# A recommender tower on one core: a third place for features, one products buffer, picks of the next step behind the first products, and one-hots made by ScalarE in step 0

**Trace summary.** How to read it: one execution, slowest core, us unless ns; L and a number is a source line. 1 busy time by engine, 2 the same in 40 slices (tenths; PEclk the granted TensorE clock), 3 DMA queues, 4 the chain that set the end, 5 groups by cost and what they waited for, 6 DMA issues and landing times.

```text
span 395.6 us, 7988 instructions
## 1 busy us (share of the span) xinstructions
PE 366.3 (93%) x3034; PEld 352.0 (89%) x3034; DVE 230.3 (58%) x707; ACT 159.8 (40%) x286; POOL 273.7 (69%) x293
## 2 busy tenths in 40 slices
PE   0879979999999989998999989999899999999986
PEld 0768869998999979998999979999899999999975
DVE  4799748950599018960499107970489505992120
ACT  2344243445423534345432534335333354225522
POOL 3777777777777777777777777777777777774020
PEclk9999999999999999999999999999999999999999
DMA  8996375634256343644255342643345342631220
GB/s 184 277 268 171 102 203 122 153 91 112 65 141 132 84 105 78 155 101 115 62 139 127 78 118 63 163 108 106 71 123 133 92 111 65 158 86 44 68 57 0
DMA packets 50073, 45.79 MB, mean 116 GB/s; under 512 B 30667, under 2 KB 41952, under 8 KB 50036
## 3 DMA queue, kind: packets, MB, share of 16 engines
q0 software_dynamic: 9152, 18.75, 19.6%
q1 hardware_dynamic: 29124, 16.18, 15.7%
q10 hardware_dynamic: 11760, 10.36, 11.0%
HBM read 39.27 MB, written 5.98 MB: 114 GB/s over the span
## 4 chain that ended last, share of the span: by engine, by line
POOL 43%; PE 39%; issue 14%; DMA 3%; ACT 1%; DVE 0%; POOLq 0%
POOL rows L315 43%; PE shared L626 14%; PE prods L709 11%; PE shared L660 4%; PE shared L638 4%; PE turned L693 3%; PE prods L638 1%; DMA rows<-in_tbl,gids 1%; DMA gids<-in_gather_ids 1%; PE shared L682 1%; DVE hid L552 0%; ACT hid L429 0%; ACT features L439 0%; ACT hid L423 0%; ACT hid L432 0%
## 5 line engine op out<-in xcount | busy, mean ns | idle before, releaser
L315 POOL DMA_INDIRECT rows<-in_tbl,gids x282 | 270.4, 959 | 90.4 <-issue 85.0
L568 DVE TENSOR_SCALAR onehot<-pids,row_id 125x256 fp32r<-125x256 int32 x552 | 172.0, 388 | 17.4 <-PE shared L626 12.6
L626 PE MATMUL shared<-onehot,halves 125*128 125x256 f32 x1152 | 151.6, 289 | 14.2 <-DVE halves L495 10.6
L626 PEld LDWEIGHTS shared<-onehot,halves 125*128 125x128 f32 x1152 | 143.5, 193 | 17.3 <-issue 11.2
L709 PEld LDWEIGHTS prods<-features 128*108 128x108 f32 x1024 | 100.2, 175 | 4.6 <-issue 2.9
L709 PE MATMUL prods<-features 128*108 128x108 f32 x1024 | 101.8, 259 | 1.7 <-ACT features L439 0.7
L451 ACT COPY products<-prods 108x864 f32<-108x864 f32 x64 | 56.2, 879 | 51.5 <-PE prods L709 51.5
L418 ACT COPY features<-shared 128x256 f32<-128x256 f32 x75 | 27.9, 373 | 114.3 <-PE shared L626 104.1
L548 DVE TENSOR_SCALAR hid<-hid,w_sb 128x256 f32<-128x256 f32 x8 | 3.2, 395 | 108.4 <-ACT hid L429 108.4
L693 PE MATMUL turned<-ident,rows 128*128 128x128 f32 x282 | 41.6, 275 | 9.0 <-DMA rows<-in_tbl,gids 8.7
L638 PE MATMUL shared<-x_half,w_half 128*128 128x256 f32 (+1 forms) x336 | 45.3, 287 | 0.0
(11 more groups left out here) (28 smaller groups left out, 82.1 us busy)
## 6 DMA issues: line engine op xcount, KB each, us to landing
pids<-in_pick_ids ACTq DMA_DIRECT2D x69, 128.0 KB
scratch<-products SPq DMA_DIRECT2D x62, 91.1 KB
rows<-in_tbl,gids POOLq DMA_INDIRECT x282
products<-in_tbl SPq DMA_DIRECT2D x10, 448.0 KB
x<-scratch SPq DMA_DIRECT2D x47, 52.0 KB
x<-in_bottom_t SPq DMA_DIRECT2D x8, 128.0 KB, 3.0
x<-scratch SPq DMA_DIRECT2D x47, 6.5 KB
hid<-in_w_pairs SPq DMA_DIRECT2D x3, 234.0 KB
```

What stands on the lines that cost most here:

```text
L315: pool.indirect_dma_start(rows[:, q % ROW_SLOTS, j * DIM:(j + 1) * DIM], None, tables[f][:, :], bass.IndirectOffsetOnAxis(ap=gids[:, s, t ...
L568: nc.vector.tensor_scalar(onehot[0:PICK_PART, w % ONEHOT_RING, :], ids[0:PICK_PART, :], row_id[0:PICK_PART, c:c + 1], None, ALU.is_equal). ...
L626: last = nc.tensor.matmul(dst, halves[0:PICK_PART, n, c, half, :], onehot[0:PICK_PART, (g * PICK_CHUNKS + c) % ONEHOT_RING, :], start=(hal ...
```

**Timings so far.**

| what | value |
|---|---|
| median of three runs | 396.25 us (396.2 to 397.3) |
| the profiled execution | 397.47 us, its span 395.6 us |
| PE (TensorE) busy | 366.3 us, 93% of the span |
| POOL (GpSimd) busy | 273.7 us, 69% |
| DVE (VectorE) busy | 230.3 us, 58% |
| ACT (ScalarE) busy | 159.8 us, 40% |
| chain of work that ended last | POOL 43%, PE 39%, issue 14%, DMA 3% |
| granted TensorE clock | full in every slice |

**Computes.**

```python
e = jnp.stack([tbl_0[ids[:, 0]], ..., tbl_26[ids[:, 26]]], axis=1)      # 2048 x 27 x 128
inter = jnp.einsum('bfd,bgd->bfg', e, e).reshape(2048, 27 * 27)[:, TRIL_IDX]   # 351 pairs
z = jnp.concatenate([r_bottom_mlp_out, inter], axis=1)
h = jnp.concatenate([z, r_bottom_mlp_out], axis=1)                      # 607 columns
h = jnp.maximum(h @ W_top1 + b_top1, 0.0)                               # 512
h = jnp.maximum(h @ W_top2 + b_top2, 0.0)                               # 256
y = h @ W_top3
```

**Change tried.** The feature gathered in addition is gathered in steps 3 and 4 only. The features buffer gets a third place, and the second tiles of odd and even steps use different ones; one products buffer is left, and a tile's product copies wait for the write of the tile before. The first four picks of the next step stand between the two tiles' products, the second layer and the sum come a step later, and in step 0 ScalarE makes one-hots 6 and 7 of tables 2 to 9, each by an Abs and a Relu. The diff, cut to its core:

```diff
-GATHERED_TOO = range(1, 6)
+GATHERED_TOO = range(3, 5)
...
+AHEAD = 4
+def slot(tile):
+    s, t = divmod(tile, TILES)
+    return t * (1 + s % 2)
...
+HELPED = range(2, NP)
+HELPED_CHUNKS = range(6, PICK_CHUNKS)
...
+def h1(unit):
+    return [("h1", unit, n) for n in range(NC1)] if unit >= 0 else []
+def h2(unit):
+    return [("h2", unit, n) for n in range(NC2)] if unit >= 0 else []
+def y(unit):
+    return [("y", unit, 0)] if unit >= 0 else []
+def picks(s):
+    return [("pick", s, n) for n in picks_of(s)] if s < STEPS else []
 def step_order(s):
     t = TILES * s
-    p = [("pick", s, n) for n in picks_of(s)]
+    p, q = picks(s), picks(s + 1)[:AHEAD]
     a, b = turns(t), turns(t + 1)
     if s == 0:
-        return (p[:4] + a[:2] + p[4:6] + a[2:4] + p[6:9] + a[4:] + p[9:] + woven(prods_of(t), b, 1)
-                + prods_of(t + 1))
-    h, y = layers(s - 1), [("y", s - 1, 0)]
-    out = p[:3] + a[:2] + p[3:6] + a[2:4] + p[6:8] + a[4:] + p[8:] + b[:1] + prods_of(t)
+        return (p[:4] + a[:2] + p[4:7] + a[2:3] + p[7:8] + a[3:4] + p[8:9] + a[4:] + p[9:] + b[:1] + prods_of(t)
+                + q[:1] + b[1:2] + q[1:2] + b[2:3] + q[2:3] + b[3:4] + b[4:] + q[3:] + prods_of(t + 1))
+    p, l1, l2 = p[AHEAD:], h1(s - 1), h2(s - 2)
+    first = p[:1] + a[:1] + p[1:2] + a[1:2] + p[2:3] + a[2:3] + l2[:1] + p[3:4] + a[3:4] + a[4:] + p[4:] + l2[1:]
+    first += prods_of(t)[:2] + y(s - 2) + prods_of(t)[2:]
     if s < STEPS - 1:
-        return (out + h[:1] + b[1:2] + h[1:2] + b[2:3] + h[2:4] + b[3:] + h[4:] + prods_of(t + 1)[:2] + y
-                + prods_of(t + 1)[2:])
-    out += h[:1] + b[1:] + h[1:2] + prods_of(t + 1) + h[2:4] + [("last", 0, 0)] + h[4:] + y
-    return out + [("last", c, 0) for c in range(1, KC1)] + layers(s)[NC1:] + [("y", s, 0)]
+        return (first + q[:1] + l1[:1] + b[:1] + q[1:2] + l1[1:2] + b[1:2] + q[2:3] + l1[2:3] + b[2:3] + l1[3:]
+                + b[3:] + q[3:] + prods_of(t + 1))
+    return (first + l1[:1] + b[:2] + l1[1:2] + b[2:] + prods_of(t + 1) + l1[2:] + [("last", 0, 0)] + h2(s - 1)
+            + y(s - 1) + [("last", c, 0) for c in range(1, KC1)] + h2(s) + y(s))
...
-        features = sb("features", [128, TILES, GROUPS, FEATURES, QUADS], fp32)
+        features = sb("features", [128, 1 + TILES, GROUPS, FEATURES, QUADS], fp32)
...
-        products = [sb(f"products{n}", [128, QUADS, FEATURES, GROUPS], fp32) for n in range(2)]
+        products = sb("products", [128, QUADS, FEATURES, GROUPS], fp32)
...
+        distance = x1_half[0][:, 0:len(HELPED_CHUNKS), :]
...
+        per_place = STAGES // 2
+        stage_places = [products[:, :, :, :].rearrange("p g j m -> p (g j m)"),
+                        features[:, TILES, :, :, :].rearrange("p m f g -> p (m f g)")]
+        staged = [stage_places[n // per_place][:, n % per_place * table_size:(n % per_place + 1) * table_size]
...
+            def help_onehots(n):
+                ids, loaded, value = pids_of(n)
+                act.wait_ge(loaded, value)
+                for k, c in enumerate(HELPED_CHUNKS):
+                    done = (n - HELPED[0]) * len(HELPED_CHUNKS)
+                    if done > 0:
+                        act.wait_ge(helped_ready, done)
+                    nc.scalar.activation(distance[0:PICK_PART, k, :], ids[0:PICK_PART, :], ACT.Abs,
+                                         bias=minus_row[0:PICK_PART, c:c + 1]).then_inc(distance_ready, 1)
+                for k, c in enumerate(HELPED_CHUNKS):
+                    w = n * PICK_CHUNKS + c
+                    wait_chunk_free(act, w)
+                    act.wait_ge(distance_ready, (n - HELPED[0]) * len(HELPED_CHUNKS) + k + 1)
+                    nc.scalar.activation(onehot[0:PICK_PART, w % ONEHOT_RING, :],
+                                         distance[0:PICK_PART, k, :].bitcast(fp32), ACT.Relu,
+                                         scale=-1.0, bias=1.0).then_inc(helped_ready, 1)
...
-                    dst = features[:, :, :, NG - 1 + n, :].rearrange("d t m g -> d (t m) g")
-                    nc.scalar.copy(dst, bank[:, 0:STEP].rearrange("d (g x) -> d x g", g=QUADS)).then_inc(shared_free, 1)
+                    if (s, n) == PICKS[NP]:
+                        act.wait_ge(low_ready, NP)
+                    second = slot(TILES * s + 1)
+                    dst = features[:, 0:second + 1:second, :, NG - 1 + n, :]
+                    nc.scalar.copy(dst, bank[:, 0:STEP].rearrange("d (g t m) -> d t m g", g=QUADS, t=TILES)
+                                   ).then_inc(shared_free, 1)
...
+                if u == 0 and tile == 0:
+                    act.wait_ge(low_ready, max(n for n in range(NP) if STAGE[n] < per_place) + 1)
+                elif u == 0:
+                    act.wait_ge(scratch_written, tile * (16 * QUADS))
...
+                            help_onehots(item[2] + 2)
...
+                    if helped(g, c):
+                        continue
...
+            def make_step_onehots(s, first, last):
+                if s < STEPS:
+                    for n in picks_of(s)[first:last]:
+                        make_onehots(s, n)
+            ahead = ONEHOT_RING - PICK_CHUNKS
+            make_onehots(0, 0)
+            make_onehots(0, 1, range(ahead))
+            low_half(0)
+            low_half(1)
+            for n in range(1, NP):
+                make_onehots(0, n, range(ahead if n == 1 else 0, PICK_CHUNKS))
+                if n + 1 not in WHOLE and n + 1 < NP:
+                    low_half(n + 1)
+            for n in WHOLE:
+                low_half(n)
+            make_step_onehots(1, 0, AHEAD)
+            split_w1()
+            for s in range(1, STEPS):
+                make_step_onehots(s, AHEAD, NP)
                 split_unit(s - 1)
-                if s < STEPS - 1:
-                    weigh(s - 1)
+                if s > 1:
+                    weigh(s - 2)
+                make_step_onehots(s + 1, 0, AHEAD)
```

More of the change, by code:

```diff
@@ L147, with helped, helped_until @@
 PICK_PLACE = {pick: g for g, pick in enumerate(PICKS)}
+def helped(g, c):
+    return g in HELPED and c in HELPED_CHUNKS
+def helped_until(g, c):
+    whole = min(max(g - HELPED[0], 0), len(HELPED)) * len(HELPED_CHUNKS)
+    return whole + (max(c + 1 - HELPED_CHUNKS[0], 0) if g in HELPED else 0)
 def pair_rows():
@@ L199, in build @@
         row_id = sb("row_id", [128, PICK_CHUNKS], fp32)
+        minus_row = sb("minus_row", [128, PICK_CHUNKS], fp32)
         table_size = PICK_CHUNKS * DIM
-        per_buffer = STAGES // 2
-        staged = [products[n // per_buffer][:, :, :, :].rearrange("p g j m -> p (g j m)")
-                  [:, n % per_buffer * table_size:(n % per_buffer + 1) * table_size]
+        per_place = STAGES // 2
+        stage_places = [products[:, :, :, :].rearrange("p g j m -> p (g j m)"),
+                        features[:, TILES, :, :, :].rearrange("p m f g -> p (m f g)")]
+        staged = [stage_places[n // per_place][:, n % per_place * table_size:(n % per_place + 1) * table_size]
                   .rearrange("p (c d) -> p c d", d=DIM) for n in range(STAGES)]
@@ L242, in build @@
         chunk_used = sem("chunk_used")
+        distance_ready = sem("distance_ready")
+        helped_ready = sem("helped_ready")
         weighted_first = sem("weighted_first")
@@ L266, in pids_of, with wait_chunk_free @@
             return pids[:, use % PIDS_RING, :], pids_loaded[use % PIDS_RING], 16 * (use // PIDS_RING + 1)
+        def wait_chunk_free(queue, w):
+            if w >= ONEHOT_RING:
+                before, used = divmod(w - ONEHOT_RING, PICK_CHUNKS)
+                if used < PICK_CHUNKS - 1:
+                    queue.wait_ge(chunk_used, before * (PICK_CHUNKS - 1) + used + 1)
+                else:
+                    queue.wait_ge(shared_full, PLACE[("pick",) + PICKS[before]] + 1)
         def write_scratch(queue, tile, quads, written):
@@ L271, in write_scratch @@
                 dst = scratch[tile % TILES, g, 0:FEATURES * FEATURES, :].rearrange("(i j) m -> i j m", i=FEATURES)
-                queue.dma_start(dst, products[tile % 2][g:PROD_ROWS:QUADS, g, :, :]).then_inc(written, 16)
+                queue.dma_start(dst, products[g:PROD_ROWS:QUADS, g, :, :]).then_inc(written, 16)
         def wait_written(queue, tile):
@@ L374, in _ @@
                         else:
-                            sp.wait_ge(onehot_ready, NP * PICK_CHUNKS)
+                            sp.wait_ge(onehot_ready, NP * PICK_CHUNKS - helped_until(NP - 1, PICK_CHUNKS - 1))
+                            sp.wait_ge(helped_ready, helped_until(NP - 1, PICK_CHUNKS - 1))
                         sp.dma_start(x1[:, 0, :], bottom_t[unit, :, :]).then_inc(bottom_loaded, 16)
@@ L437, in copy_turned @@
                 width = turn_width(tile, i)
-                dst = features[:, tile % TILES, :, TURN_WIDTH * i:TURN_WIDTH * i + width, :]
+                dst = features[:, slot(tile), :, TURN_WIDTH * i:TURN_WIDTH * i + width, :]
```

(28 more changed lines are left out.)

**Outcome.** The kernel needs nearly the same time, 0.3% less.

The kernel with the change takes 395.18 us (median of 20 runs, 393.99 to 396.56), the kernel before beside it 396.19 us (20 runs). The ratio is 0.997, 95% interval 0.9957 to 0.9982: faster by 1.0 us, between 0.7 and 1.7 us, where 6 us were forecast. The traced execution after is the lowest of its 20 (393.99 us, span 392.2 us), that of before a high one; so the two traces lie 3.4 us apart. They are used for where time went, the medians for how much.

A forecast was written before the change was run, and what follows sets the result against it. TensorE and GpSimd together were taken to bound the kernel. 5.4 us more work less 8.7 and 3.6 us of waits gives -6.9 us; with about 1 us of waits left, -6 us: 390.2 us, range 385.5 to 394.5.

The forecast's parts named there:

- The step that failed: Between the two tiles' products: one products buffer costs nothing, as four picks (8.4 us), first layer and turns lie between.
- GpSimd's 1.26 us a gather binds: GpSimd issues gathers without a pause, 45.5 us per step with 36; 6 fewer end it 7.6 us earlier.
- the forecast's terms for it: On TensorE: 8.7 us of gathered-row waits go nearly whole; 6.3 us of matmuls come, 0.9 us of transposes go.
- cover for late gathers: Three next-step picks ahead of the second tile's last transposes help the 8.7 us wait for gathered rows go nearly whole.
- every microsecond of busy TensorE for work: TensorE, busy 366.3 of 395.6 us, gets 5.4 us more work, which must be paid by waits that go.
- the wait for one-hots: TensorE in step 0: the 3.6 us wait shrinks as VectorE drops 16 one-hots of 388 ns; part may stay.
- ScalarE as the new limit: Step 0: ScalarE, at half load, takes two instructions per one-hot and may become the limit, keeping part of 3.6 us.
- The forecast's slow case: ScalarE holds up feature copies, 3 us in step 0, and waits on writes, half a microsecond at 16 tiles: 401 us; slower 0.07.

**Why the prediction was wrong.**

The forecast was 390.2 us, 385.5 to 394.5; 395.18 us was measured. The direction was right, the size was not: 1.0 us came in place of 6.

**The step that failed.** "The single products buffer should cost nothing: four picks, the first layer and the turns lie between the two tiles' products." It weighed the write of a tile's products to the scratch tensor against TensorE's work in between, and never asked when the write would be issued. From issue to landing that write took 5.2 us, and even in step 0, where no first layer stands between, the four picks and turns took 9.2 us. But in step 0 tile 0's write was issued only at 62.9 us, 12.6 us after the products had been copied out. SyncE's program has three loads of first-layer weights ahead of it. These wait for VectorE, and the change puts one-hots for four picks ahead of VectorE's part. With two buffers tile 1's products would go into the other (this order was not run with two). With one, ScalarE's copies waited, and TensorE stood still for 7.5 us from 61.4 us on. It then ran at a granted clock of 0.62 of full speed for 5.2 us, which cost 2.1 us more. This is the main cause of the missing gain. With tile 0's write issued ahead of the weight loads, and nothing else altered, no wait for product copies was left and the kernel took 389.3 us. With VectorE's weight split put ahead of those one-hots instead, SyncE untouched, it took 390.3 us. With the first weight split ahead of the one-hots and the third weight load behind the write it took 388.5 us, on another chip. The single buffer alone held nothing up, even in a kernel with only transposes between the two tiles' products; with the late write it did.

**Fewer gathers.** The forecast said that GpSimd's 1.26 us a gather binds, and that 6 gathers less free more than the three added picks cost. The direction held, and the size was too low: with the write first, going back to 282 gathers raised the time from 389.3 to 396.1 us, by 6.8 us, where the forecast's terms for it (8.7 us of waits gone, 5.4 us of work added) leave 3.3. In these two traces the waits for gathered rows differ by 8.2 us, but TensorE's busy time only by 2.3 us (366.1 and 363.8), not 5.4. A bound would have been better than that sum. Six gathers at 1.26 us are 7.6 us, and 396.25 - 7.6 = 388.6 us is, as an estimate from the trace before, what GpSimd's pace allows. The kernel with both ends of the stall freed is close to it, with a median of 388.5 us (387.4 to 391.3) and 3.5 us of waits for gathered rows in its trace, which is of its slowest execution.

**Picks ahead.** The forecast had them only as cover for late gathers. They do more. With no pick ahead and the write first, the kernel took 403.2 us, 13.9 us more than with four. Only 2.7 us of that are waits for gathered rows in its trace. The waits of products for ScalarE's copies of transposed rows rose from 0.4 to 5.1 us, as no pick covers these copies. TensorE's busy time rose by 6.7 us for the same 3076 matmuls; some 1.7 us of that is a lower clock, and some 2 us is one run of six picks that waited for one-hots in short pauses.

The forecast took every microsecond of busy TensorE for work. But from the kernel before to the kernel with the change its busy time hardly rose, from 366.3 to 366.6 us, although 48 matmuls came in and 6 transposes went. The kernel before had short pauses between matmuls inside its busy time: the last two picks of step 7 took 4.53 us, against 3.83 with four ahead, while VectorE, which makes their one-hots, was busy for 18.6 us of the 20 from 340 us on. The Trainium skill, in Perfetto Trace Analysis, section Tensor Engine Instruction (MATMUL, LD_WEIGHTS), says that the profiler computes the end of a matmul and does not observe it. The traces fit this, though none shows the true end: with four picks ahead and with none, a pick's matmul reads 292 and 291 ns on average, while the busy time of the same matmuls reads 366.1 and 372.8 us.

**One-hots by ScalarE in step 0.** The forecast let the wait for one-hots shrink by most of 3.6 us and feared ScalarE as the new limit. Both are in the trace: that wait fell to 0.5 us, the first products of step 0 started at 42.8 us instead of 46.1, and ScalarE was busy for 9.9 of the 10 us from 20 to 30 us, with 2.0 us of new waits for its feature copies. How much of the 3.3 us the help alone gave was not run by itself.

**The forecast's slow case** was ScalarE held up behind the previous tile's write at each of 16 tiles. In the trace it came true at one tile, for 7.5 us of TensorE's time, and at no other.

**What to carry to other kernels.**

Before a double buffer is given up, look up where the transfer that frees the single one stands in its queue, and what each instruction ahead of it waits for, above all in the first round, when loads of constants share that queue. Moving work ahead on one engine delays whatever stands behind it there, and other engines' queues with it. Where two engines are near balance, give the gain as the smaller of two bounds, here the last gather's time, and do not read a busy TensorE as one that could not be faster.

**What the runs showed of the hardware.**

TensorE's granted clock fell behind waits of different lengths: to 0.62 on average for 5.2 us after 7.5 us of waiting in the kernel with the change, and to 0.60 for 3.5 us after 2.9 us in the kernel with the write first. So the 2.9 us wait cost another 1.5 us: a pick took 3.42 us in place of 1.91. In the kernel with both ends of the stall freed, without such a wait, it stayed at 1.00 from 42 to 85 us, but fell to 0.66 from 360 to 365 us, behind three waits of 0.6, 0.6 and 0.35 us within 3 us. There 64 product matmuls took 7.94 us in place of 6.24. The Trainium skill, in TensorE: Matmul & The Clock Gate, section HAM oscillation, says that a wait for data can drop the array to half its clock, so that the next work starts slow; the traces here agree, with 32 product matmuls at 5.10 us in place of 3.04 behind the 7.5 us wait.
